# Low halves of rotated heads on VectorE instead of GpSimd, exponential biases for two score units in one instruction, and new orders on all engines of an attention block

## The edit

The subtraction that makes the low halves moves from POOL to DVE, and POOL now waits for it before it overwrites `rotated`. ACT makes the biases of units 0 and 1, 2 and 3, 4 and 5 in one instruction each, which waits for the maxima of both units. The low halves of the probabilities, one DVE instruction of 1024 elements, become two of 512. Each engine's order of pieces within a step is rewritten; PE makes score unit 3 of a step at the end of the step before; POOL's first sequence is taken out of its loop. The cut parts of the diff put the prologues of ACT and DVE in line with that.

```diff
--- before.py
+++ after.py
@@ -196,7 +196,7 @@
 
             def turn_probs(b, p):
 
-                sp.wait_ge(s_p_lo, per_step(b, p, 1, 1))
+                sp.wait_ge(s_p_lo, per_step(b, p, KVS, KVS))
                 if not before_step(b, p, 2):
                     sp.wait_ge(s_heads, per_step(b, p - 2, TT, 1))
                 sp.dma_start_transpose(p_t[:, p % 2].rearrange("p j s g n -> p (j s g) n"),
@@ -275,18 +275,13 @@
             def rotate(b, p, t):
 
                 pool.wait_ge(s_mult, per_step(b, p, TT, t + 1))
+                if not before_step(b, p, 1):
+                    pool.wait_ge(s_lo, per_step(b, p - 1, TT, t + 1))
                 halves = products[:, t].rearrange("p c (h a d) -> p c h a d", a=2, d=HALF)
                 out = rotated[:, t].rearrange("p (h a d) -> p h a d", a=2, d=HALF)
                 for a in range(2):
                     pool.tensor_tensor(out[:, :, a], halves[:, 0, :, a], halves[:, 1, :, 1 - a],
                                        ALU.add).then_inc(s_rot, 1)
-
-            def low_parts(b, p, t):
-                pool.wait_ge(s_hi, per_step(b, p, TT, t + 1))
-                pool.wait_ge(s_rot, per_step(b, p, 2 * TT, 2 * t + 2))
-                whole = rotated[:, t].rearrange("p (h d) -> p h d", d=DH)
-                pool.tensor_tensor(stacked[:, t, 0:RH, 1], whole, stacked[:, t, 0:RH, 0],
-                                   ALU.subtract).then_inc(s_lo, 1)
 
             def low_values(b, p):
 
@@ -305,9 +300,6 @@
                 zero, one, two = is_step(b, p), is_step(b, p + 1), is_step(b, p + 2)
                 if norm and p == 0:
                     square_rough(b + 1)
-                if one:
-                    low_values(b, p + 1)
-                    low_parts(b, p + 1, 1)
                 if zero:
                     normalize(b, p, 2)
                 if norm and p == 0:
@@ -319,13 +311,12 @@
                 if two:
                     rotate(b, p + 2, 0)
                 if zero:
+                    low_values(b, p)
                     normalize(b, p, 4)
                 if norm and p == 0:
                     exact_rstd(b + 1)
                 if zero:
                     normalize(b, p, 5)
-                if two:
-                    low_parts(b, p + 2, 0)
                 if one:
                     normalize(b, p + 1, 0)
                 if two:
@@ -339,12 +330,15 @@
             exact_rstd(0)
             step(0, -2, False)
             step(0, -1, False)
-            if n_seq > 1:
-                with pool.Fori(0, n_seq - 1) as b:
+            for p in range(STEPS):
+                step(0, p, p == 0 and n_seq > 1)
+            if n_seq > 2:
+                with pool.Fori(1, n_seq - 1) as b:
                     for p in range(STEPS):
                         step(b, p, p == 0)
-            for p in range(STEPS):
-                step(n_seq - 1, p, False)
+            if n_seq > 1:
+                for p in range(STEPS):
+                    step(n_seq - 1, p, False)
 
         @block.scalar
         def _(act):
@@ -404,9 +398,11 @@
 
             def exps(b, p, u):
                 heads, keys = unit[u][3:]
-                act.wait_ge(s_max, per_step(b, p, UNITS, u + 1))
-                act.activation(bias[:, u, 0:heads], negmax[:, u, 0:heads], ACT.Copy, scale=SOFTMAX_SCALE).then_inc(s_bias, 1)
-                act.wait_ge(s_bias, per_step(b, p, UNITS, u + 1))
+                if u % 2 == 0:
+                    act.wait_ge(s_max, per_step(b, p, UNITS, u + 2))
+                    act.activation(bias[:, u:u + 2, 0:heads], negmax[:, u:u + 2, 0:heads], ACT.Copy,
+                                   scale=SOFTMAX_SCALE).then_inc(s_bias, 1)
+                    act.wait_ge(s_bias, per_step(b, p, UNITS // 2, u // 2 + 1))
                 for h in range(heads):
                     last = act.activation(probs[:, u, h * keys:(h + 1) * keys],
                                           scores[u % 3][:, h * keys:(h + 1) * keys], ACT.Exp,
@@ -437,61 +433,60 @@
             def step(b, p, norm):
 
                 back, zero, one, two = is_step(b, p - 1), is_step(b, p), is_step(b, p + 1), is_step(b, p + 2)
+                if norm and p == 0:
+                    rough_rstd(b + 1)
+                if one:
+                    high_values(b, p + 1)
+                    high_parts(b, p + 1, 0)
                 if zero:
                     exps(b, p, 0)
                 if one:
-                    high_parts(b, p + 1, 0)
-                if norm and p == 0:
-                    rough_rstd(b + 1)
-                if back:
-                    copy_p1(b, p - 1, 3)
+                    swapped_keys(b, p + 1, 0)
                 if zero:
                     exps(b, p, 1)
                 if back:
                     copy_p1(b, p - 1, 4)
                     heads_hi(b, p - 1, 0)
-                if one:
-                    swapped_keys(b, p + 1, 0)
-                if back:
                     copy_p1(b, p - 1, 5)
+                if zero:
+                    high_probs(b, p, 0)
                 if one:
                     copy_values(b, p + 1, 1)
                 if zero:
-                    high_probs(b, p, 0)
                     exps(b, p, 2)
+                    exps(b, p, 3)
+                if back:
+                    heads_hi(b, p - 1, 1)
+                if zero:
+                    high_probs(b, p, 1)
                 if one:
                     high_parts(b, p + 1, 1)
-                if back:
-                    heads_hi(b, p - 1, 1)
-                if zero:
-                    high_probs(b, p, 1)
-                    exps(b, p, 3)
+                if zero:
+                    exps(b, p, 4)
+                if norm and p == 1:
+                    high_xn(b + 1)
                 if one:
                     swapped_keys(b, p + 1, 1)
                 if zero:
-                    exps(b, p, 4)
                     exps(b, p, 5)
                     copy_p1(b, p, 2)
-                if norm and p == 1:
-                    high_xn(b + 1)
+                    copy_p1(b, p, 3)
                 if two:
                     copy_values(b, p + 2, 0)
-                    high_values(b, p + 2)
 
...
             for p in range(STEPS):
                 step(0, p, n_seq > 1)
@@ -561,6 +556,12 @@
                                              table[:, t, c].unsqueeze(1).broadcast_to([P, RH, DH]), ALU.mult)
                 last.then_inc(s_mult, 1)
 
+            def low_parts(b, p, t):
+                dve.wait_ge(s_hi, per_step(b, p, TT, t + 1))
+                whole = rotated[:, t].rearrange("p (h d) -> p h d", d=DH)
+                dve.tensor_tensor(stacked[:, t, 0:RH, 1], whole, stacked[:, t, 0:RH, 0],
+                                   ALU.subtract).then_inc(s_lo, 1)
+
             def maxima(b, p, u):
                 dve.wait_ge(s_scores, per_step(b, p, UNITS, u + 1))
                 heads, keys = unit[u][3:]
@@ -572,11 +573,11 @@
                 heads = unit[u][3]
                 dve.reciprocal(inverse[:, u, 0:heads], sums[:, u, 0:heads]).then_inc(s_recip, 1)
 
-            def low_probs(b, p):
-
-                dve.wait_ge(s_p_hi, per_step(b, p, KVS, KVS))
-                dve.scalar_tensor_tensor(p_parts[:, :, 1].rearrange("p j g n -> p j (g n)"), probs[:, 0:KVS], P_SCALE,
-                                         p_parts[:, :, 0].rearrange("p j g n -> p j (g n)"), ALU.mult,
+            def low_probs(b, p, u):
+
+                dve.wait_ge(s_p_hi, per_step(b, p, KVS, u + 1))
+                dve.scalar_tensor_tensor(p_parts[:, u, 1].rearrange("p g n -> p (g n)"), probs[:, u], P_SCALE,
+                                         p_parts[:, u, 0].rearrange("p g n -> p (g n)"), ALU.mult,
                                          ALU.subtract).then_inc(s_p_lo, 1)
 
             def heads_lo(b, p, t):
@@ -619,65 +620,78 @@
             def step(b, p, after, norm, later):
 
                 back, zero, one, two = is_step(b, p - 1), is_step(b, p), is_step(b, p + 1), is_step(b, p + 2)
-                if back:
-                    heads_lo(b, p - 1, 1)
-                if zero:
-                    low_probs(b, p)
-                    maxima(b, p, 5)
+                if zero:
                     recips(b, p, 3)
+                if one:
+                    low_parts(b, p + 1, 1)
+                if zero:
+                    recips(b, p, 4)
                 if two:
                     multiply(b, p + 2, 0)
+                if later and p == 3:
+                    norm_moments(b + 2)
                 if one:
                     maxima(b, p + 1, 0)
                     maxima(b, p + 1, 1)
-                if zero:
-                    recips(b, p, 4)
-                if later and p == 3:
-                    norm_moments(b + 2)
                 if back:
                     add_heads(b, p - 1)
+                if two:
+                    low_parts(b, p + 2, 0)
+                if norm and p == 1:
```

(54 more changed lines are left out.)

## The program it belongs to

```python
def attention(x, Wq, Wkv, Wo):               # B, T, D = 16, 256, 256; 32 query heads, 8 key heads, width 64
    q = (x @ Wq).reshape(B, T, HQ, DH).transpose(0, 2, 1, 3)
    kv = (x @ Wkv).reshape(B, T, 2, HK, DH)
    ...
    q = q * cos + _rotate_half(q) * sin
    k = k * cos + _rotate_half(k) * sin
    scores = jnp.einsum('bhqd,bhkd->bhqk', q, k) * scale
    scores = jnp.where(causal, -jnp.inf, scores)
    attn = jax.nn.softmax(scores.astype(jnp.float32), axis=-1)
    out = jnp.einsum('bhqk,bhkd->bhqd', attn, v)
    return out.transpose(0, 2, 1, 3).reshape(B, T, HQ * DH) @ Wo

x = x + attention(_layernorm(x), Wq, Wkv, Wo)
x = x + ffn(_layernorm(x), ...)              # mixture of experts; the change leaves it alone
```

## Where the time went without the edit

| | before |
|---|---|
| time, median of 3 | 1731.07 us (1727.07 to 1731.29) |
| the profiled execution | 1729.36 us, span 1727.6 us |
| busy over the whole span | PE 90%, PEld 62%, ACT 76%, DVE 67%, POOL 66% |
| slices 2 to 23 of 40 (attention) | PE 9 tenths, ACT 9, POOL 8 to 9, DVE 7 to 8 |
| TensorE clock granted in these slices | 9 tenths or more of full speed |

### One profiled run, no edit

The page is one execution under the profiler, slowest core; times in us unless marked ns, Lnnn a source line. Parts: engine busy times, 40 slices in busy tenths (PEclk is TensorE's granted clock), DMA queues, the critical chain, the costliest instruction groups (busy, mean ns, idle before and its releaser), DMA issues. The chain is left out here.

```text
span 1727.6 us, 42223 instructions
## 1 busy us (share of the span) xinstructions
PE 1562.9 (90%) x12404; PEld 1072.6 (62%) x12405; DVE 1164.1 (67%) x2643; ACT 1311.9 (76%) x4488; POOL 1144.0 (66%) x1200
## 2 busy tenths in 40 slices
PE   4899999999999999999999965688796999999995
PEld 2566666666666666666666644344455777777753
DVE  4777777787787777778777644556664444457756
ACT  4999999999999999999999933444433666666631
POOL 4989999998999999999999710366570000057546
PEclk8999999999999999999999965789898999999997
DMA  7555444555555555546555466633343433368733
GB/s 176 96 98 107 105 104 104 116 105 102 109 110 100 96 113 111 107 99 116 110 94 106 90 139 149 226 111 134 111 143 102 128 122 127 123 200 242 223 108 116
DMA packets 459871, 214.99 MB, mean 124 GB/s; under 512 B 362844, under 2 KB 450029, under 8 KB 459757
## 3 DMA queue, kind: packets, MB, share of 16 engines
q1 hardware_dynamic: 447469, 179.84, 45.0%
q0 software_dynamic: 12288, 33.57, 6.5%
HBM read 70.73 MB, written 54.53 MB: 73 GB/s over the span
## 5 line engine op out<-in xcount | busy, mean ns | idle before, releaser
L300 POOL TENSOR_TENSOR probs<-probs,inverse 128x512 f32<-128x512 f32 x384 | 464.6, 1215 | 30.2 <-DVE inverse L573 30.0
L411 ACT ACTIVATE probs<-scores,bias 128x128 f32<-128x128 f32 (+1 forms) x1024 | 419.5, 418 | 12.5
L1494 POOL DMA_INDIRECT xt<-expert_results,placeu_all x128 | 125.4, 980 | 297.7 <-DMA expert_results<-e_y 254.4
L567 DVE TENSOR_REDUCE negmax<-scores 128x2 f32<-128x512 f32 (+1 forms) x384 | 251.5, 681 | 7.6 <-PE scores L733 7.4
L560 DVE TENSOR_TENSOR products<-proj,table 128x640 f32<-128x640 f32 x256 | 197.5, 812 | 57.3 <-PE proj L714 57.3
L1072 POOL DMA_INDIRECT token_rows<-rows,placeu x128 | 129.4, 1011 | 157.4 <-DVE placeu L1224 120.7
L281 POOL TENSOR_TENSOR rotated<-products 128x320 f32<-128x320 f32 x256 | 215.2, 862 | 27.2 <-DVE products L560 27.1
L733 PE MATMUL scores<-heads_t 128*128 128x128 f16 (+1 forms) x2048 | 229.1, 247 | 0.0
L288 POOL TENSOR_TENSOR stacked<-rotated,stacked 128x640 f16<-128x640 f32 x128 | 180.8, 1413 | 46.2 <-ACT stacked L396 46.1
L713 PE MATMUL proj<-wq_hi,xn_t 128*128 128x512 f16 x512 | 191.1, 386 | 18.2 <-DVE wkv_lo L549 14.0
L411 ACT ACTIVATION_READ_ACCUMULATOR probs<-scores,bias 128x1 f32 x1024 | 204.1, 199 | 0.0
(11 more groups left out here) (216 smaller groups left out, 3510.9 us busy)
## 6 DMA issues: line engine op xcount, KB each, us to landing
e_x_in<-token_rows SPq DMA_DIRECT2D x160, 128.0 KB
expert_results<-e_y SPq DMA_DIRECT2D x160, 128.0 KB
token_rows<-zeros SPq DMA_DIRECT2D x64, 128.0 KB, 1.9
gu<-_ffn_expert_gate_up_dram SPq DMA_DIRECT2D x16, 352.0 KB
x_in<-in_L_attn_x_dram SPq DMA_DIRECT2D x16, 256.0 KB, 3.0
x_res<-in_L_attn_x_dram SPq DMA_DIRECT2D x16, 256.0 KB, 3.1
x_scratch<-x_out SPq DMA_DIRECT2D x16, 256.0 KB, 2.4
x<-x_scratch SPq DMA_DIRECT2D x8, 512.0 KB, 4.6
```

Of the source, the lines that this page charges most:

```text
L300: pool.tensor_tensor(pr, pr, inverse[:, u, 0:heads].unsqueeze(2).broadcast_to([P, heads, keys]), ALU.mult).then_inc(s_norm, 1)
L411: last = act.activation(probs[:, u, h * keys:(h + 1) * keys], scores[u % 3][:, h * keys:(h + 1) * keys], ACT.Exp, bias=bias[:, u, h:h + 1] ...
L567: dve.tensor_reduce(negmax[:, u, 0:heads], scores[u % 3][:, :].rearrange("p (h k) -> p h k", k=keys), AX.X, ALU.max, negate=True).then_inc ...
```

## On the chip

New time over old: 1.008, so slower.

| | before | after |
|---|---|---|
| time, median | 1730.34 us | 1743.64 us (1741.45 to 1745.33) |
| ratio | | 1.008, 95% interval 1.0061 to 1.0098 |
| span of the profiled execution | 1727.6 us | 1743.6 us |
| one attention step | 14.82 us | 15.03 us |

The account below looks back on a forecast made before the run. The prediction took ACT and PE as nearly full in attention, with PE limiting ACT's saving to 0.25 to 0.5 us a step. At 0.38 us over 64 steps, 24 us came off, giving 1707 us, range 1690 to 1732.

Parts of the forecast that it names:

- ACT gets 0.6 us a step lighter: Attention step on ACT: three bias instructions of 206 ns each go, leaving ACT 14.0 us of work from about 14.6.
- the step then shrinks until PE sets it: Attention step: ACT's saved 0.6 us, worth 39 us over 64 steps, would shorten it until PE stops most of it.
- PE lets through 0.25 to 0.5 us a step: Attention step on PE: its idle time and its waits allow this fall, 16 to 32 us over 64 steps.
- 53.5 steps in 800 us, 14.95 us each: Attention step length before the change, taken from 321 normalizations at six a step.
- The 0.5 us: PE's waits a step: heads_second 18.8 us for ACT's copies and scores 8.4 us for transposed heads, taken together.
- my 24: Whole attention: the gain in us expected from 0.38 us a step over 64 steps.
- the low halves cost DVE 1.6 us a step: Two subtractions moved from POOL, priced by DVE's 640-element product at 812 ns, giving DVE 13.2 us a step.
- The risk I named: DVE, in order, waits for ACT's high halves, delaying maxima and reciprocals: half a microsecond more a step, 1763 us; slower 0.13.

## Looking back

### Why the prediction was wrong

I forecast 1707 us with a range of 1690 to 1732; it was 1743.6, and the direction was wrong too.

**The main cause of the slowdown is one place in DVE's new order.** The reciprocal of score unit 4, which waits for ACT's exponentials, stands ahead of the products of the heads two steps later. With only those two swapped the kernel took 1719.4 us instead of 1743.6, 24 us less, and 0.56% less than the kernel before (interval of the ratio 0.9926 to 0.9962). The new order on ACT has the high half of the rotated heads ahead of the exponentials, and by the orders and one step of the timeline that makes a loop of it: exponentials of unit 4, reciprocal, products, rotation on GpSimd, high half, exponentials of the next step. In the changed kernel ACT sat idle 21.2 us of 800 for the rotated heads, with the two swapped 2.6 us. Leaving out half of the rotation of one tile, on an engine idle for 75 of 260 us, gave 1717.3 us and left ACT no such wait: the rotation is on the path. That ACT's new order is needed to close the loop is read from the timeline and not shown by a run.

Point by point:

- *That ACT gets 0.6 us a step lighter: the removal was right, but the busy time fell less.* Three bias instructions of about 0.2 us went. Busy share times step gives ACT 253.68 / 260 x 14.82 = 14.46 us before and 243.97 / 260 x 15.03 = 14.10 after, only 0.36 less; over sixty whole steps it is 14.34 and 13.97, 0.37 less. Other ACT instructions took a little longer (accumulator reads 199 to 208 ns, 16 a step; copies of probabilities 600 to 622 ns). With single biases in the new orders the reads took 199 to 200 ns and the copies 607; why, no run settles.
- *The step that failed: that the step then shrinks until PE sets it.* I subtracted 0.6 us from ACT's busy time and compared totals of engines. ACT works in order, and its time outside work grew from 0.36 to 0.93 us a step, by 0.57, which is more than the 0.36 it saved: the difference is the loss of 0.21 us a step, 13.4 us in 64. Two waits that it did not have before fill most of that time, 0.40 us a step for the rotated heads and 0.28 for the maxima. The second costs nothing that shows: it is 14.7 us of 800 in the kernel with the reciprocal and the products swapped, and without pairing, where it is gone, the kernel was no faster (1747.1 us). The diff showed the reciprocal and the high half moving; I read the new orders as neutral and followed no chain from engine to engine through them.
- *That PE lets through 0.25 to 0.5 us a step, down to 14.45 to 14.7: too much, and not reached.* With the reciprocal and the products swapped PE is busy for 259.3 of 260 us and a step takes 14.60 us. That is 0.22 less than before the change, nearly the 0.25 that PE's busy time had left. That 14.60 lies in my span is luck: I took 53.5 steps in 800 us, 14.95 us each, from a count of normalizations that is three short, and the starts of the additions into `x_out` give 14.82. The 0.5 us was a misreading as well. It came from waits of PE's weight loads, which overlap its matmuls; the matmuls themselves waited for these two things, before the change, for 12.1 us of 800 or 0.22 a step:

```profile
PE heads_out L770 <- ACT pt L428: 6.2, 18, 0.7
PE scores L729 <- DMA heads_t<-stacked: 5.9, 10, 0.9
```

So even with the two swapped the gain is 0.56%, about 10 us, and not my 24. In the changed kernel PE was busy for 250.2 of 260 us, and its matmuls waited 0.48 us a step for DVE's low half of the head results (25.3 us of 800), which in turn waited for ACT's high half (16.2 us). The Trainium skill ("Perfetto Trace Analysis", section "Optimization Strategies") says to work on the engines that block the critical path when the matmul engine idles waiting for others. The traces here agree, with PE idle for 9.85 of 260 us in the changed kernel and for 0.67 with the two swapped, and they add that the blocking was by order, on DVE, which had 34.5 of 260 us idle.
- *That the low halves cost DVE 1.6 us a step, at 812 ns each: near.* They took 919 ns in the mean, 1.84 us a step. DVE's whole busy time, by share times step, grew from 11.5 to 13.0 us, by 1.5.
- *The risk I named, DVE in order waiting for ACT and delaying others, with 1763 us:* the right engine and the right kind of fault, but by another link. I named the wait for high halves and gave slower a chance of 0.13. In the changed kernel what held the products was the reciprocal's wait for exponentials. DVE's amount of work wasn't the cause: with half of the low halves left out (0.66 us a step) the kernel took 1744.8 us, and DVE only waited longer. The link that I named does exist: with the high half moved behind the exponentials of unit 0 the kernel took 1763.8 us, DVE waiting 64 us of 800 for it. That is another kernel than the one forecast, so its nearness to my 1763 us is no hit.
- *What pairing the biases is worth depends on the order.* In the changed kernel, one bias instruction for each unit costs 3.4 us (1747.1 us), within the noise of the two; with the products ahead of the reciprocal it costs 12.6 us by the ratios and 14.5 by the medians (1733.9 against 1719.4 us). So in the good order the gain over the kernel before hangs on the pairing: the new orders and the moved low halves without it come out at 1.0017 of that kernel (interval 1.0006 to 1.0028).

Left open: the low halves on GpSimd in the new orders weren't tried, so what that move is worth by itself isn't known. The new orders of PE and GpSimd weren't tried alone either.

### What to carry to other kernels

When several engines are each above 90% and work in fixed orders, don't subtract a saving from the busiest engine's total: take each instruction that the diff moved ahead of another, ask what it waits for and what stands behind it, and follow that until it comes back to the same engine a step later. A short instruction that waits for another engine (here a reciprocal of 0.17 us) doesn't belong ahead of a long one that starts a chain and is ready. An engine with idle time can still set the pace; shortening one of its instructions in a run shows whether it does.

### What the runs showed of the hardware

DVE's subtraction and GpSimd's normalization hold each other up. DVE's low half (two inputs in SBUF) takes 0.80 to 0.82 us alone or when it starts first, but about 1.0 to 1.1 us when it starts during a normalization on GpSimd. One of each in the changed kernel, and GpSimd's side:

```profile
503.49 0.81 DVE L562 TENSOR_TENSOR stacked<-rotated,stacked 128x640 f16<-128x640 f32 x1
...
508.98 1.08 DVE L562 TENSOR_TENSOR stacked<-rotated,stacked 128x640 f16<-128x640 f32 x1
```

```profile
503.65 1.54 POOL L295 TENSOR_TENSOR probs<-probs,inverse 128x512 f32<-128x512 f32 x1 [1.56 <-DVE inverse L574]
...
508.34 1.04 POOL L295 TENSOR_TENSOR probs<-probs,inverse 128x512 f32<-128x512 f32 x1
```

The first normalization starts while DVE's low half runs (503.49 to 504.30) and takes 0.5 us more than the second, so the moved subtraction lengthens one normalization a step. In the mean the normalizations still became shorter, from 1212 to 1123 ns: before the change one a step took up to 2.0 us, beside DVE's low halves of the probabilities, then 1024 elements in one instruction. The Trainium skill ("SBUF — State Buffer", section "SBUF: two separate sides") says that a DVE instruction with two SBUF inputs and a GpSimd instruction that reads SBUF take a shared pair of ports by turns, whoever starts first keeping it for the whole instruction. The trace agrees with the taking of turns: both late starters are longer, GpSimd's by 0.50 us where the two overlap by 0.65, and DVE's by 0.27 where they overlap by 0.40. That it is a little less than the overlap no run here explains. The time didn't hang on it: with half of DVE's low halves left out the normalizations took 1068 ns in the mean, and the kernel 1744.8 us against 1743.6.
